# A post-norm attention and feed-forward layer on eight cores: a new order of all engines where the two halves mix

## The chip, the cores and the metric

The kernel runs on the 8 cores of one Trainium2 chip. Each core takes one of the 8 sequences (2048 tokens of 512 numbers) and never talks to another core. The metric is the device time in microseconds of the slowest core. TensorE does the matmuls and writes PSUM; VectorE and ScalarE read PSUM and SBUF; GpSimd reads SBUF; SyncE and ScalarE issue the DMAs. In the rows PE is TensorE, PEld its weight loads, DVE is VectorE, ACT is ScalarE, POOL is GpSimd, SP is SyncE.

## The reference, cut to what matters

```python
q = softmax(x @ Wq, axis=-1)          # over the 512 columns
k = softmax(x @ Wk, axis=-2)          # over the 2048 tokens
v = x @ Wv
ctx = (k.T @ v) / sqrt(32)
y = (q @ ctx) / 512
x = layernorm(x + y @ Wo + bo)        # first norm, gives x1
w = int4_quantised(kernel)
x = layernorm(x + x @ w + bias + (x @ a) @ b)   # second norm; a, b have rank 16
```

All is fp32. The layer norms have no gain and no offset, eps is 1e-5.

## The kernel before, in words

A core's 2048 tokens are 16 tiles of 128. Each fp32 operand of a matmul is split in a high and a low piece, and a product takes three matmuls per chunk of 128 (high x high, high x low, low x high), so 12 matmuls of 128x512 for one tile (`product`, L839). The feed-forward weight is exact in one piece, so it takes 8 matmuls and one for the low-rank part.

There is one function `walk` (L65) that calls named steps in one written order. Every engine runs `walk` with its own table of steps and so issues its own instructions in that order. Each engine's queue is in order; semaphores tie the engines. The order of the work is therefore written by hand, and moving a step moves it on every engine that has a part in it.

The first 139 us load and split weights, form K and its column maxima, form Q tiles 0 to 11 and G = x.T exp(K). The product M (the 512x512 matrix `attn` that stands for everything between q and y @ Wo + bo) follows. Then comes the stretch that the change is about. Its steps are, with s or t the tile:

- `A(s)`, on PE: 12 matmuls, q tile times `attn`, into one of four PSUM banks. A(s) waits for y_sum of tile s-4.
- `Y(s)`: DVE adds the residual (L783), takes the moments (L776, L778); POOL turns the variance into 1/std by an add and a power (L449, L451).
- `N1(s)`: DVE subtracts the mean and multiplies by 1/std (L790). The result is x1, kept in `rows`.
- `W1(s)`: DVE transposes x1 in 32x32 blocks (L711); ScalarE issues its store to DRAM. `L1(s)`: SyncE issues four loads that bring it back turned, into a ring of 8 (`x1_raw`).
- `T(s)`: ScalarE makes the high piece of turned x1 (L591), POOL the low piece (L471). `TP` does the same for q tiles (L547, L466 on POOL for tiles from 11 on).
- `U(t)`, for even t, on PE: 8 matmuls that form the low-rank product of tiles t and t+1. It needs the low pieces of both. `Uhigh(t)` on ScalarE (L524) and `Ulow(t)` on DVE (L611) split it.
- `F(t)`, on PE: 8 matmuls of the feed-forward (L980), then one with the low-rank pieces (L984), which waits for `Ulow`. F(t) waits for z_sum of tile t-3.
- `Z(t)`: as Y, for the second norm (L795, L776, L778, then L455 and L457 on POOL). `N2(t)`: DVE makes -mean/std (L822), ScalarE normalises (L598), SyncE stores the output. For the last tile both halves of the 512 columns go separately (`Zhalf`) and DVE normalises (L819).
- `Q(q)`, `Qx(q)`, `W(q)`, `L(q)`: the last four q tiles (12 to 15) are formed among A(0) to A(3), with a row maximum (L704), an exponential (L542), a block transpose (L711), a store and loads.

In one round s of the mixed loop the order before is A, Y, U if it is the first, T(s-3), F, U and Uhigh of the next pair, Q and its softmax, Z of the tile fed before, Ulow, N1, W1, N2, L1. F runs in rounds 6, 8, 9, 10, 12, 13 and 14. After round 15 only U, F, Z, N2 and the last T are left. Q tiles and x1 tiles share one ring of two turned buffers (`block_turned`).

Of the kernel before, what the change touches and what calls it, by code (L numbers as in the profile page):

```python
# [43 lines left out]
RING = 3  # L44
WV, WO = 0, 1
# [19 lines left out]
def walk(do):  # L65
# [61 lines left out]
    for j in range(TILES):  # L127
# [32 lines left out]
    softmax(TILES - LATE - 1)  # L160
# [3 lines left out]
    def feeds(s):  # L164

        return s >= LATE + 2 and s % 4 != 3

    t = 0
    shown = 0
    for s in range(TILES):  # L170
# [3 lines left out]
        ends = shown < t
        if feeds(s) and t == 0:
            step("U", t)
        if s >= 3:
            step("T", s - 3)
        if feeds(s):
            step("F", t)  # L180
            t += 1

        pair = None
        if s == TILES - 1:
            pair = t + t % 2
        elif t > 0 and t % 2 == 0 and feeds(s + 1):
            pair = t
# [3 lines left out]
        if q < TILES:  # L191
            step("Q", q)
            softmax(q)
        elif q < TILES + 3:
            step("TP", q - 3)
            if q == TILES:
                turned(q)
        if ends:
            step("Z", shown)
        if pair:  # L200
            step("Ulow", pair)
        step("N1", s)
        if t == 0 and feeds(s + 1):
            step("Uhigh", t)
            step("Ulow", t)
        step("W1", s)
        if ends:
            step("N2", shown)
            shown += 1
        step("L1", s)  # L210

    paired = pair
    turned_at = {TILES - 8: TILES - 3, TILES - 7: TILES - 2, TILES - 5: TILES - 1}
    for t in range(t, TILES):
        pair = t + 1 if t % 2 == 1 and paired < t + 1 < TILES else None
        if pair:
            step("U", pair)
            step("Uhigh", pair)
        if t > shown:
            step("Z", t - 1)  # L220
        if pair:
            step("Ulow", pair)
        if t in turned_at:
            step("T", turned_at[t])
        step("F", t)
        if t > shown + 1:
            step("N2", t - 2)
    step("Zhalf", 0)
    step("N2", TILES - 2)
# [4 lines left out]
def build(nc, x, xT, Wq, Wk, WvTo, bo, kernel, a6, b6, out):  # L234
# [4 lines left out]
    with ctx:  # L239
# [3 lines left out]
        def sem(name):  # L243
# [57 lines left out]
        keys = sb("keys", [P, TILES, D], fp32, early)  # L301
        wk32, wq32 = keys[:, 0:CH, :], keys[:, TILES - CH:TILES, :]
# [7 lines left out]
        attn = sb("attn", [P, 2, CH, D], fp32r)  # L310

# [8 lines left out]
            a_psum y_sum y_stats y_mean y_var y_rstd x1_ready x1T_high x1T_low blocks_turned f_psum z_sum z_stats  # L320
            z_mean z_var z_rstd z_shift out_ready last_ready vop_high vop_low vo_psum vo_high vo_low wk_high wk_low
# [9 lines left out]
        stored = sem("stored")  # L331
        turned_stored = [sem(f"turned_stored{i}") for i in range(2)]
# [16 lines left out]
        def _(sp):  # L349
# [46 lines left out]
            def L(t):  # L396
# [5 lines left out]
                load(turn(t, False), raw[:, t % 2, :], raw_loaded[t % 2])  # L402

            def L1(t):
# [5 lines left out]
                load(turn(t, True), x1_raw[:, t % X1_RAW, :], x1_loaded[t % X1_RAW])  # L410
# [5 lines left out]
        def _(pool):  # L416
# [30 lines left out]
            def Y(t):  # L447
                pool.wait_ge(S["y_mean"], t + 1)
                tt(stats1[:, t, 1:2], stats1[:, t, 1:2], eps[:, :], ALU.add).then_inc(S["y_var"], 1)  # L449
                pool.wait_ge(S["y_var"], t + 1)  # L450
                tt(stats1[:, t, 2:3], stats1[:, t, 1:2], half_neg[:, :], ALU.pow).then_inc(S["y_rstd"], 1)  # L451

            def Z(t):
                pool.wait_ge(S["z_mean"], t + 1)
                tt(stats2[:, t, 1:2], stats2[:, t, 1:2], eps[:, :], ALU.add).then_inc(S["z_var"], 1)  # L455
                pool.wait_ge(S["z_var"], t + 1)
                tt(stats2[:, t, 2:3], stats2[:, t, 1:2], half_neg[:, :], ALU.pow).then_inc(S["z_rstd"], 1)  # L457

            def Zhalf(h):
                if h == 1:  # L460
                    Z(TILES - 1)
# [567 lines left out]
```

## Time and profile before

| | |
|---|---|
| median of 3 runs | 265.78 us (263.87 to 285.16) |
| the profiled execution | 264.52 us |
| its span, first to last instruction | 262.4 us (slowest core; the others 259.7 to 262.1) |
| outside the span | 2.1 us |
| busy in the span | PE 248.0, DVE 190.6, ACT 109.9, POOL 79.2 us |
| mean granted TensorE clock | 0.986 to 0.999 of full speed |

The span is one core's. The busy time of an engine is a sum over its instructions; matmuls overlap by pipelining, so the distance from one start to the next tells their pace (0.23 us for 128x512), not the duration printed. In a row of the timeline the brackets hold the idle time of the engine just before the instruction and what ended it.

### The profile page before, as it was taken

How to read it: one execution, taken by the hardware profiler on the slowest of the kernel's cores; microseconds unless marked ns; L12 is line 12 of the kernel's file. 1: busy time of each engine (PE TensorE's matmuls, PEld its weight loads, DVE VectorE, ACT ScalarE, POOL GpSimd, SP SyncE). 2: the span in 40 equal slices, each digit the busy share in tenths (PEclk: the TensorE clock that was granted, in tenths of full speed). 3: DMA queues.
4: the chain of work that ended last, by engine and by line, in shares of the span. 5: the costliest groups of instructions: out<-in, count | busy, mean ns of one | idle time of the engine just before them, and what ended most of it. 6: DMA issues, size and time to landing. Idle time of an engine off the chain costs nothing.

```text
span 262.4 us, 3343 instructions; the slowest of 8 cores (259.7 to 262.4 us)
## 1 busy us (share of the span) xinstructions
PE 248.0 (95%) x1097; PEld 200.0 (76%) x1097; DVE 190.6 (73%) x336; ACT 109.9 (42%) x201; POOL 79.2 (30%) x115
## 2 busy tenths in 40 slices
PE   4999999999999999999999999999799997998991
PEld 1488888888888888888888888888688876886780
DVE  0463678794575698777737558779888998999974
ACT  1462565423565556677623232223222142143542
POOL 1000025000051233332300001245756446446732
PEclk9999999999999999999999999999999999999999
DMA  6999998421004224122211113557644445454334
GB/s 153 275 322 280 329 273 277 151 83 42 0 0 132 70 80 120 60 75 69 81 40 42 41 40 119 160 158 212 177 141 130 109 163 168 100 173 161 120 122 160
DMA packets 32369, 35.48 MB, mean 135 GB/s; under 512 B 3328, under 2 KB 19840, under 8 KB 32352
## 3 DMA queue, kind: packets, MB, share of 16 engines
q1 hardware_dynamic: 27744, 26.88, 35.8%
q10 hardware_dynamic: 4608, 8.39, 8.5%
q8 instruction: 9, 0.15, 0.2%
q14 instruction: 8, 0.07, 0.1%
HBM read 22.68 MB, written 12.58 MB: 134 GB/s over the span
## 4 chain that ended last, share of the span: by engine, by line
PE 67%; DVE 23%; issue 4%; POOL 3%; DMA 2%; POOLq 0%; DVEq 0%
PE bank L844 14%; PE bank L846 14%; PE bank L845 14%; DVE moments L776 6%; PE bank L909 6%; PE bank L908 6%; PE bank L910 6%; DVE rows L790 5%; DVE rows L783 3%; DVE rows L795 3%; PE bank L864 3%; DMA keys<-in_WvTo 2%; DVE ffn L711 2%; PE bank L980 1%; POOL stats L451 1%
## 5 line engine op out<-in xcount | busy, mean ns | idle before, releaser
L445 POOL TENSOR_TENSOR keys<-keys,kmax 128x512 f32<-128x512 f32 x16 | 20.8, 1299 | 57.8 <-DVE xnp L611 24.1
L980 PE MATMUL bank<-wk,xp 128*128 128x512 f32 (+1 forms) x136 | 32.1, 379 | 0.0
L980 PEld LDWEIGHTS bank<-wk,xp 128*128 128x128 f32 x136 | 24.3, 188 | 4.8
L598 ACT ACTIVATE rows<-rows,stats 128x512 f32<-128x512 f32 x15 | 12.2, 817 | 34.4 <-DVE stats L822 34.4
L844 PE MATMUL bank<-attn,xp 128*128 128x512 f32 x64 | 25.3, 396 | 0.0
L845 PE MATMUL bank<-attn,xp 128*128 128x512 f32 x64 | 25.3, 395 | 0.0
L846 PE MATMUL bank<-attn,xp 128*128 128x512 f32 x64 | 25.3, 395 | 0.0
L844 PE MATMUL bank<-wq,xp 128*128 128x512 f32 x64 | 25.2, 394 | 0.0
L542 ACT ACTIVATE exp_q<-bank,q_negmax 128x512 f32<-128x512 f32 x16 | 11.0, 688 | 33.8 <-DVE q_negmax L704 31.1
L846 PE MATMUL bank<-wq,xp 128*128 128x512 f32 x64 | 25.0, 390 | 0.0
L844 PE MATMUL bank<-wk,xp 128*128 128x512 f32 x64 | 24.9, 389 | 0.0
L845 PE MATMUL bank<-wk,xp 128*128 128x512 f32 x64 | 24.9, 389 | 0.0
L846 PE MATMUL bank<-wk,xp 128*128 128x512 f32 x64 | 24.9, 389 | 0.0
L845 PE MATMUL bank<-wq,xp 128*128 128x512 f32 x64 | 24.9, 389 | 0.0
L449 POOL TENSOR_TENSOR stats<-stats,eps 128x1 f32<-128x1 f32 x16 | 3.7, 234 | 65.1 <-DVE stats L778 65.1
L776 DVE BATCH_NORM_STATS2 moments<-rows 128x6 f32<-128x512 f32 x31 | 21.5, 695 | 1.1
L471 POOL TENSOR_TENSOR xp<-keys,xp 128x512 fp32r<-128x512 f32 x16 | 20.6, 1285 | 0.0
L505 ACT ACTIVATE keys<-bank 128x512 f32<-128x512 f32 x16 | 9.5, 596 | 22.7 <-PE bank L846 22.7
L591 ACT ACTIVATE xp<-keys 128x512 fp32r<-128x512 f32 x16 | 10.0, 624 | 21.4 <-DVE ffn L711 21.4
L790 DVE TENSOR_SCALAR rows<-rows,stats 128x512 f32<-128x512 f32 x16 | 15.8, 986 | 3.3 <-POOL stats L451 3.1
L908 PE MATMUL bank<-ekp,xnp 128*128 128x512 f32 x44 | 17.1, 389 | 0.0
L909 PE MATMUL bank<-ekp,xnp 128*128 128x512 f32 x44 | 17.1, 389 | 0.0
(126 smaller groups left out, 554.5 us busy)
## 6 DMA issues: line engine op xcount, KB each, us to landing
turned<-ffn ACTq DMA_DIRECT2D x32, 256.0 KB, 2.0
rows<-in_x SPq DMA_DIRECT2D x16, 256.0 KB, 11.9
ffn<-turned SPq DMA_DIRECT2D x64, 64.0 KB, 2.2
keys<-turned SPq DMA_DIRECT2D x64, 64.0 KB, 2.2
out_dram<-rows SPq DMA_DIRECT2D x16, 256.0 KB, 2.1
rows<-in_xT SPq DMA_DIRECT2D x3, 1024.0 KB, 17.7
keys<-in_WvTo SPq DMA_DIRECT2D x4, 512.0 KB, 7.6
keys<-in_Wk SPq DMA_DIRECT2D x1, 1024.0 KB, 12.6
```

Of the source, the lines that this page charges most:

```text
L445: tt(keys[:, j, :], keys[:, j, :], kshift[:, :], ALU.subtract).then_inc(S["k_shifted"], 1)
L471: tt(by_chunk(xp[:, t, LO, :]), by_token(x1_raw[:, t % X1_RAW, :]), by_chunk(xp[:, t, HI, :]).bitcast(fp32), ALU.subtract).then_inc(S["x1T ...
L598: nc.scalar.activation(rows[:, t, :], rows[:, t, :], identity, bias=stats2[:, t, 3:4], scale=stats2[:, t, 2:3]).then_inc(S["out_ready"], 1)
L776: V.bn_stats(place, v).then_inc(seen, 1)
L790: V.tensor_scalar(rows[:, t, :], rows[:, t, :], stats1[:, t, 0:1], stats1[:, t, 2:3], ALU.subtract, ALU.mult).then_inc(S["x1_ready"], 1)
L844: mm(bank, left(HI, c), right(HI, c), start=c == 0, stop=False)
L845: mm(bank, left(HI, c), right(LO, c), start=False, stop=False)
L846: last = mm(bank, left(LO, c), right(HI, c), start=False, stop=c == CH - 1)
L908: mm(SUMS[c][:, :], high, ekp[k][:, HI, :], start=j == 0, stop=False)
L909: mm(SUMS[c][:, :], high, ekp[k][:, LO, :], start=False, stop=False)
L910: last = mm(SUMS[c][:, :], low, ekp[k][:, HI, :], start=False, stop=end)
L980: mm(bank[:, part], xp[:, t, piece, chunk(c)], ffn[:, HI, c, part], start=c == 0 and piece == HI, stop=False)
```

## The change

It has five parts.

1. The loop over s is written anew, with tables that say in which round each tile is fed (FED), and where T, TP and L stand. F(0) moves from round 6 to round 7, and the seven fed rounds are 7, 8, 9, 11, 12, 14 and 15 (before: 6, 8, 9, 10, 12, 13, 14). In a round, U and Uhigh of an even tile now stand ahead of A, F stands behind A; Z of the tile fed the round before and Ulow stand ahead of Y. N1(s-1) stands at the head of round s; W1(s-1) follows Z, or follows Y(s) when round s-1 fed nothing.
2. N1 goes from DVE to ScalarE as an activation with scale 1/std and bias -mean/std, like N2. DVE makes -mean (one 128x1 instruction behind the moments), POOL multiplies it by 1/std (a third 128x1 instruction). Z gets the same two in the place of L822.
3. x1 tiles get their own ring of four turned buffers and four semaphores; q tiles keep the ring of two.
4. The low pieces become steps of their own, TPlow and Tlow, so that POOL and DVE may do them elsewhere than ScalarE does the high ones. TP(13), TP(14), TP(15) move from rounds 4, 5, 6 to rounds 8, 9, 11. Qx of q tiles 11 to 15 moves one round later.
5. Buffers of the G stage (`xnp`, `ekp`) now share memory with the new ring.

```diff
 X1_RAW = 8
 RING = 3
+X1_TURNED = 4
+FED = (None,) * 7 + (0, 1, 2, None, 3, 4, None, 5, 6)
+TURNED_AT = (None,) * 3 + (0, 1, None, 2, 3, None, 4, 5, 6, 7, 8, 9, 10)
+TP_AT = (9, 10, 11, 12, None, None, None, None, 13, 14, None, 15, None, None, None, None)
+L_AT = (11, 12, 13, None, None, None, 14, None, None, 15) + (None,) * 6
+LATE_TURNED_AT = {7: 11, 8: 12, 9: 13, 10: 14, 11: 15}
...
+    def short(s):
+        return s >= LATE and FED[s] is None
+    for s in range(TILES + 1):
+        q = s + TILES - LATE
+        f = FED[s] if s < TILES else None
+        before = FED[s - 1] if s > 0 else None
+        low_rank = f is not None and f % 2 == 0
+        if s > 0:
+            step("N1", s - 1)
+        if s <= LATE:
+            step("Qx", q - 1)
+        if low_rank:
+            step("U", f)
+            step("Uhigh", f)
+        if before is not None:
+            step("Z", before)
+        if low_rank:
+            step("Ulow", f)
+        if s == TILES:
+            step("U", before + 2)
+            step("Uhigh", before + 2)
+            step("T", LATE_TURNED_AT[before + 1])
+        if s > 0 and not short(s - 1):
+            step("W1", s - 1)
+            step("L1", s - 1)
+        if s == TILES:
+            step("Ulow", before + 2)
+            step("Tlow", LATE_TURNED_AT[before + 1])
+            step("N2", before)
+            break
+        if TP_AT[s] is not None:
+            step("TP", TP_AT[s])
+        if TURNED_AT[s] is not None:
+            step("T", TURNED_AT[s])
+            if before is not None:
+                step("Tlow", TURNED_AT[s])
+        if before is not None:
+            step("N2", before)
         step("A", s)
         step("Y", s)
...
+        if s <= LATE:
+            step("W", q - 1)
+        if L_AT[s] is not None:
+            step("L", L_AT[s])
+        if s > 0 and short(s - 1):
+            step("W1", s - 1)
+            step("L1", s - 1)
+        if TP_AT[s] is not None:
+            step("TPlow", TP_AT[s])
+        if TURNED_AT[s] is not None and before is None:
+            step("Tlow", TURNED_AT[s])
+        if f is not None:
+            step("F", f)
+        if q < TILES:
+            step("Q", q)
+
+    first = FED[TILES - 1] + 1
+    for t in range(first, TILES):
+        pair = t + 1 if first < t < TILES - 1 and t % 2 == 1 else None
         if pair:
             step("U", pair)
             step("Uhigh", pair)
+        step("F", t)
+        if t == first:
+            continue
+        step("Z", t - 1)
         if pair:
             step("Ulow", pair)
+        if t in LATE_TURNED_AT:
+            step("T", LATE_TURNED_AT[t])
+            step("Tlow", LATE_TURNED_AT[t])
+        step("N2", t - 1)
     step("Zhalf", 0)
-    step("N2", TILES - 2)
     step("Zhalf", 1)
     step("N2", TILES - 1)
...
+            def normaliser(stats, t, mean, var, rstd):
+                pool.wait_ge(mean, t + 1)
+                tt(stats[:, t, 1:2], stats[:, t, 1:2], eps[:, :], ALU.add).then_inc(var, 1)
+                pool.wait_ge(var, t + 1)
+                tt(stats[:, t, 2:3], stats[:, t, 1:2], half_neg[:, :], ALU.pow).then_inc(rstd, 1)
+
+            def shift_of(stats, t, negmean, rstd, shift):
+                pool.wait_ge(negmean, t + 1)
+                pool.wait_ge(rstd, t + 1)
+                tt(stats[:, t, 3:4], stats[:, t, 3:4], stats[:, t, 2:3], ALU.mult).then_inc(shift, 1)
...
+            def N1(t):
+                act.wait_ge(S["y_shift"], t + 1)
+                nc.scalar.activation(rows[:, t, :], rows[:, t, :], identity, bias=stats1[:, t, 3:4],
+                                     scale=stats1[:, t, 2:3]).then_inc(S["x1_ready"], 1)
...
+            def negative_mean(stats, t, mean, negmean):
+                dve.wait_ge(mean, t + 1)
+                V.tensor_scalar(stats[:, t, 3:4], stats[:, t, 0:1], -1.0, None, ALU.mult).then_inc(negmean, 1)
...
-            def N1(t):
-                dve.wait_ge(S["y_rstd"], t + 1)
-                V.tensor_scalar(rows[:, t, :], rows[:, t, :], stats1[:, t, 0:1], stats1[:, t, 2:3],
-                                ALU.subtract, ALU.mult).then_inc(S["x1_ready"], 1)
```

## Rows read from the trace of the kernel before

**Rows 1.** Busy time by stretch, slowest core; the columns are named in the first line.

```profile
core 1: us, PE busy (x) PEld busy (x) DVE busy (x) ACT busy (x) POOL busy (x), PEclk, DMA share, GB/s
160.00:170.00 10.00, 10.00 (x45) 8.09 (x44) 8.72 (x17) 2.83 (x6) 1.21 (x3) 1.00 0.54 166
...
180.00:190.00 10.00, 8.46 (x41) 6.70 (x40) 8.53 (x14) 2.74 (x5) 6.84 (x8) 1.00 0.67 185
```

**Rows 2.** Timeline of PE: start us, duration us, engine, line, what [idle before <-releaser].

```profile
184.75 1.10 PE L962 MATMUL bank<-xp,a_pieces 128*96 128x256 f32 x8
185.69 1.98 PE L980 MATMUL bank<-wk,xp 128*128 128x512 f32 x8
189.22 0.50 PE L984 MATMUL bank<-b_pieces,wq 96*128 96x512 f32 x1 [1.54 <-DVE wq L611]
...
197.22 1.10 PE L962 MATMUL bank<-xp,a_pieces 128*96 128x256 f32 x8
198.16 0.40 PE L844 MATMUL bank<-attn,xp 128*128 128x512 f32 x1
...
200.96 2.00 PE L980 MATMUL bank<-wk,xp 128*128 128x512 f32 x8
...
218.17 0.50 PE L984 MATMUL bank<-b_pieces,wq 96*128 96x512 f32 x1 [1.72 <-DVE wq L611]
...
238.11 0.50 PE L984 MATMUL bank<-b_pieces,wq 96*128 96x512 f32 x1 [1.13 <-DVE wq L611]
...
249.24 1.15 PE L962 MATMUL bank<-xp,a_pieces 128*96 128x256 f32 x8 [0.43 <-POOL xp L471]
...
252.28 2.00 PE L980 MATMUL bank<-wk,xp 128*128 128x512 f32 x8
...
254.35 1.12 PE L980 MATMUL bank<-wk,xp 128*128 128x256 f32 x8
```

**Rows 3.** Timeline of DVE: one N1 early, the round of the first stall, the end.

```profile
161.17 0.50 DVE L790 TENSOR_SCALAR rows<-rows,stats 128x512 f32<-128x512 f32 x1
...
187.22 1.49 DVE L790 TENSOR_SCALAR rows<-rows,stats 128x512 f32<-128x512 f32 x1 [0.93 <-POOL stats L451]
188.74 0.42 DVE L611 TENSOR_TENSOR wq<-bank,wq 16x256 fp32r<-16x256 f32 x1
189.19 0.71 DVE L711 STREAM_TRANSPOSE ffn<-rows 128x512 f32<-128x512 f32 x1
189.94 0.75 DVE L783 SCALAR_TENSOR_TENSOR rows<-bank,q_recip,rows 128x512 f32<-128x512 f32 x1
190.72 0.69 DVE L776 BATCH_NORM_STATS2 moments<-rows 128x6 f32<-128x512 f32 x1
191.45 0.18 DVE L778 BATCH_NORM_AGGREGATE stats<-moments 128x2 f32<-128x6 f32 x1
...
254.55 0.75 DVE L795 SCALAR_TENSOR_TENSOR rows<-bank,w_scale,rows 128x512 f32<-128x512 f32 x1 [0.33 <-PE bank L984]
...
259.37 0.55 DVE L819 TENSOR_SCALAR rows<-rows,stats 128x512 f32<-128x512 f32 x1 [0.93 <-POOL stats L457]
```

**Rows 4.** Timeline of POOL: one normaliser and the low piece behind it.

```profile
191.71 0.19 POOL L449 TENSOR_TENSOR stats<-stats,eps 128x1 f32<-128x1 f32 x1 [1.88 <-DVE stats L778]
191.98 0.55 POOL L451 TENSOR_TENSOR stats<-stats,half_neg 128x1 f32<-128x1 f32 x1
192.50 1.29 POOL L471 TENSOR_TENSOR xp<-keys,xp 128x512 fp32r<-128x512 f32 x1
```

**Rows 5.** Timeline of ACT: an N2, a T and a Uhigh in a row.

```profile
199.99 0.82 ACT L598 ACTIVATE rows<-rows,stats 128x512 f32<-128x512 f32 x1 [4.13 <-DVE stats L822]
200.71 0.62 ACT L591 ACTIVATE xp<-keys 128x512 fp32r<-128x512 f32 x1
201.23 0.45 ACT L524 ACTIVATE wq<-bank,one_rows 96x256 fp32r<-96x256 f32 x1
```

**Rows 6.** DMA issues of the page: KB each, median us to landing.

```profile
keys<-turned SPq DMA_DIRECT2D x64, 64.0 KB, 2.2
```

**Rows 7.** Busy time and clock on core 3; columns as in the first group.

```profile
218.00:220.00 2.00, 2.00 (x7) 1.53 (x6) 1.90 (x5) 1.22 (x2) 0.04 (x1) 0.50 0.52 171
```

More of the change, by code:

```diff
@@ L159, in walk @@
     step("Q", TILES - LATE - 1)
[L160 to L170, printed above, removed]
-        q = s + TILES - LATE
+    step("TP", TILES - LATE - 4)
+    step("TPlow", TILES - LATE - 4)
+    step("W", TILES - LATE - 2)
+    step("L", TILES - LATE - 2)
+    def short(s):
+        return s >= LATE and FED[s] is None
+    for s in range(TILES + 1):
+        q = s + TILES - LATE
+        f = FED[s] if s < TILES else None
[32 more added lines that the diff above has]
+            step("N2", before)
@@ L172, in walk @@
         step("A", s)
         step("Y", s)
[L174 to L187, printed above, removed]
+        if s <= LATE:
+            step("W", q - 1)
+        if L_AT[s] is not None:
+            step("L", L_AT[s])
@@ L190, in walk @@
             step("Uhigh", pair)
[L191 to L199, printed above, removed]
+        step("F", t)
+        if t == first:
+            continue
+        step("Z", t - 1)
         if pair:
             step("Ulow", pair)
[L202 to L227, printed above, removed]
+        if t in LATE_TURNED_AT:
+            step("T", LATE_TURNED_AT[t])
+            step("Tlow", LATE_TURNED_AT[t])
+        step("N2", t - 1)
     step("Zhalf", 0)
-    step("N2", TILES - 2)
     step("Zhalf", 1)
@@ L301, in build @@
         keys = sb("keys", [P, TILES, D], fp32, early)
+        xnp = [sb(f"xnp{i}", [P, 2, D], fp32r, early) for i in range(2)] + [wk[:, LO, 2:4, :]]
+        ekp = [sb(f"ekp{i}", [P, 2, D], fp32r, early) for i in range(2)] + [wk[:, LO, 0:2, :]]
         wk32, wq32 = keys[:, 0:CH, :], keys[:, TILES - CH:TILES, :]
@@ L310, in build @@
         attn = sb("attn", [P, 2, CH, D], fp32r)
+        x1_turned = [sb(f"x1_turned{i}", [P, D], fp32) for i in range(X1_TURNED)]
         banks = [ctx.enter_context(nc.psum_tensor(f"bank{i}", [P, D], fp32)) for i in range(8)]
@@ L331, in build @@
         stored = sem("stored")
+        x1_stored = [sem(f"x1_stored{i}") for i in range(X1_TURNED)]
         turned_stored = [sem(f"turned_stored{i}") for i in range(2)]
@@ L401, in L @@
                     sp.wait_ge(S["pT_low_pool"], t - 1 - POOL_FROM)
-                load(turn(t, False), raw[:, t % 2, :], raw_loaded[t % 2])
+                sp.wait_ge(turned_stored[t % 2], 16 * (t // 2 + 1))
+                load(t, raw[:, t % 2, :], raw_loaded[t % 2])
             def L1(t):
@@ L445, in E, with TPlow @@
                 tt(keys[:, j, :], keys[:, j, :], kshift[:, :], ALU.subtract).then_inc(S["k_shifted"], 1)
[L447 to L461, printed above, removed]
-            def TP(t):
+            def TPlow(t):
                 if t >= POOL_FROM:
@@ L467, in TP, with Tlow @@
                        ALU.subtract).then_inc(S["pT_low_pool"], 1)
-            def T(t):
+            def Tlow(t):
                 pool.wait_ge(S["x1T_high"], t + 1)
@@ L705, in Qx, with turn_blocks @@
                                 ).then_inc(S["q_max"], 1)
[L707 to L712 removed]
+            def turn_blocks(place, tile, turned_there):
+                V.transpose(place.rearrange("p (o c r) -> p c o r", o=QUADS, c=CH),
+                            tile.rearrange("p (c o r) -> p c o r", c=CH, o=QUADS)).then_inc(turned_there, 1)
             def W(t):
```

64 lines of the change are left out of this document (34 added, 30 removed).

## The prediction

> **What bounds the kernel now.** I read the busy time by stretch first. Up to 180 us PE is never idle: between 160 and 170 it is busy for 10.00 of 10 us although DVE is busy for 8.72; between 180 and 190 it falls to 8.46 [rows 1]. The reader is to see that PE is the bound and that something breaks it only where attention and feed-forward mix. So the next view is the timeline of PE, searched for gaps. After 140 us it has just four: 1.54 us ahead of the low-rank matmul of F(0), 1.72 ahead of that of F(4), 1.13 ahead of that of F(8), all released by a DVE line (Ulow), and 0.43 ahead of U(14), released by POOL's low piece [rows 2]. Third, the timeline of DVE at the first gap: DVE idles 0.93 us for POOL's 1/std, does N1 in 1.49 us, and only then Ulow [rows 3]. Ulow was held by an N1 that stands in front of it. That N1 took 0.50 us at 161 us [rows 3], when POOL did nothing.
>
> **What the gaps are worth.** The printed gaps are not all. A matmul that restarts takes a little longer than its pace, so I take the whole stretch. From U(0) at 184.75 to F(15) at 254.35 is 69.60 us. In it lie nine A, fifteen F and eight U. An A is 200.96 - 198.16 = 2.80 us, a U is 198.16 - 197.22 = 0.94, an F is 254.35 - 252.28 = 2.07 [rows 2]. The work is 9 x 2.80 + 15 x 2.07 + 8 x 0.94 = 63.77 us, so **5.8 us** of the stretch is not work. That is all the change can win here: it removes no matmul.
>
> **Part by part.**
>
> *N1 leaves DVE.* On DVE it costs 1.49 us in a round where POOL works and 0.50 where not [rows 3]; as an activation it is the form of N2, 0.82 us, and the next activation starts 0.72 after it [rows 5]. DVE's load of a round: Y is 0.78 + 0.73 up to the aggregate at 191.45, which takes 0.18; with the new -mean behind it, which must wait for that aggregate, I take 0.30 together, so 1.81. That -mean is a 128x1 instruction not in the trace; between 0.04 (only the wait) and 0.55 (POOL's power, the dearest 128x1 row) I take 0.12, as it is nearest to the 0.18 aggregate on the same engine. Z is the same 1.81, W1 0.71, Ulow 0.45 [rows 3]. A fed round then has 1.81 + 1.81 + 0.71 = 4.33 us of DVE, 4.78 with Ulow, against 2.80 + 2.07 = 4.87 of PE, 5.81 with U. A round without F has 2.52 against 2.80. Before, with Y and Z at 1.61, W1, L822 and an N1 of 0.50 to 1.49, the fed round had 4.5 to 5.5. So PE becomes the bound in every kind of round, by 0.3 to 1.0 us.
>
> *The round trip of N1 grows.* From the start of Y(s) to the end of the aggregate are 1.69 us. POOL follows in 0.1 to 0.25 us, its add to its power is 0.27 and the power 0.55 [rows 4]. The third instruction (-mean x 1/std) is not in the trace: 0.19 as the add at its cheapest, 0.55 as the power at the other end; I take 0.25 with its wait, nearest to the add, and 0.55 goes in the range. So the shift is there 1.69 + 0.1 + 0.27 + 0.55 + 0.25 = 2.9 us after Y starts, N1 has ended at 3.7, and W1 ends at 4.45. DVE's own work ahead of W1 in a fed round, Y and a Z that can start 2.07 later, ends at 3.9, so W1 hardly waits. The loop Y, N1, W1, next Y is 4.45 against 4.87 of PE: 0.4 us of slack.
>
> *U and Uhigh ahead of A, F behind it.* This is what takes the three Ulow gaps away. Uhigh(t) stands behind N1 on ScalarE: it starts at 3.7 after the Y of the round, takes 0.45, and Ulow ends at 4.7. The matmul that waits for it now comes after F (2.07), U (0.94), A (2.80) and eight of F's (1.84): 7.65 us. Slack 3 us. Tightest is F(0), with a round ahead of it that feeds nothing. A(6) ends at 184.75, Y(6) starts at 184.95, N1(6) ends near 188.6, Uhigh near 189.0, Ulow(0) near 189.4. PE does U(0), A(7) and eight matmuls, and asks at 184.75 + 0.94 + 2.80 + 1.84 = 190.3. Slack 0.9. The cover is A(7); without it the gap of 1.54 would stay. Y(7) queues behind this Ulow and starts 0.8 late, which costs PE nothing, as A waits only for a tile four back.
>
> *POOL's queue.* TP(13) to TP(15) and their 1.3 us leave rounds 4 to 6 and come to rounds 8, 9 and 11; POOL then has in round 9 two normalisers and two low pieces, 2 x 1.1 + 2 x 1.25 = 4.7 of 5.81 us. N1(9) is some 0.6 late, DVE falls 0.2 behind, PE nothing. The q tiles are wanted by A(13) at 214.7, some 17 us later. In the last phase POOL is the nearest to being the bound: per tile 1.1 + 1.25 = 2.35 us against 2.07 + 0.47 of PE. Walking the queue with these numbers gives Tlow(11) 0.7, Tlow(13) 0.4 and Tlow(15) 0.45 us ahead of U(10), U(12) and U(14). T(15) stands behind Uhigh(12) as before, but the gap of 0.43 at U(14) [rows 2] was POOL waiting for a DVE that ran behind PE there, which it no longer does. With a third POOL instruction of 0.55 these slacks go and U(12), U(14) wait 0.3 each.
>
> *Transport, SyncE, early rounds.* A tile's way out and back is a store, four loads at 2.2 us [rows 6] and the queues; x1(15) is out 4.8 us after A(15) ends, back by 11.5 and asked for at 14. L(15) now stands behind two output stores on SyncE, 10 us ahead of its use. The own ring and the late Qx cost nothing: three products, 8.4 us, lie between a Q and the Q that takes its bank, and cover the exponential. If that were wrong PE would show a gap before 176 us.
>
> *The end.* From Z(14) at 254.55 to the last normaliser at 259.37 [rows 3] is DVE, POOL, DVE. Z(14) is longer by the -mean, 0.2; L822 leaves from between the halves, 0.1. I count +0.2 us for the sum, 0 to 0.4 in the range.
>
> **A page against the rows.** At POOL's work N1 took 1.49 us on DVE, against 0.50 without and 0.82 for the same arithmetic on ScalarE [rows 3, 5]. The Trainium skill, "ScalarE: Activation LUTs", Rules for kernel authors, says of add and mul to use VectorE, not ScalarE. By that rule the move would lengthen each tile's chain (0.82 for 0.50) and win DVE only 0.5 us a tile; the row under load says 1.5. The same skill in "GPSIMD Engine Reference", Key points, says GpSimd shares its SBUF interfaces with VectorE instructions in a two-port mode; by that rule, this trace agrees.
>
> **Sum.** Span 262.4 - 5.8 + 0.2 = 256.8; 2.1 us lie outside it, so 258.9; I add 0.2 for U(12) and U(14), whose slacks are smaller than what I don't know of POOL's third instruction: **259.1 us**. The profiled execution (264.52) lies 1.3 us below the median of the runs (265.78) and 0.65 over the lowest; against the one the forecast is 2.0% less, against the other 2.5%.
>
> **Rivals.**
>
> 1. *POOL takes DVE's place* (the third instruction at 0.55 or more, low pieces at 1.5): per tile of the last phase 0.3 to 0.6 us more, so PE waits ahead of U(8) to U(14), 1 to 3 us in all: 260 to 262. For it: slacks of 0.4 against a price I bound only by a factor of three. Against: the rows of that phase are steady.
> 2. *The low-rank gaps stay in part*: Uhigh behind N1 on ScalarE replaces Ulow behind N1 on DVE. F(0) and one or two more wait 1 to 1.5 us: 261.5 to 263. Against: slack 3 us at all but F(0). A restart can also cost clock: after a gap of 1.7 us core 3 ran at 0.50 of full speed for 2 us [rows 7], the lower level of 1.2 GHz, so at least 1 us more per such gap, which DVE's lag hides now and nothing would then.
> 3. *Slower: the round trip of N1 sets the round.* Place: W1(s-1) on DVE waits for ScalarE, and Y(s) stands behind it. Let the trip be e longer than 3.7 us. The seven fed rounds then lose e - 0.4 each, and PE can let DVE lag some 3 us. PE starts to lose at e = 0.8, and the gain is gone at e = 1.7; at e = 2 the loss is 7 x 1.6 - 3 = 8 us, 267; at 2.5 it is 271. For it: three engines where there were two. Against: the bounds above give e at most 0.6.
> 4. *The change doesn't do what it says*: the gaps come of something else and Ulow was only last: 264 to 265.
>
> **How the numbers follow.** Forecast 0.62, rival 1 0.20, rival 2 0.09, rival 3 0.05, rival 4 0.04. The forecast's own range is 258.0 (a run as much below the profiled one as the lowest, the end at 0) to 260.0. The range of 8 in 10 takes in rival 1 and the lower part of rival 2: 258.0 to 262.3. A measurement of this kernel tells about 2% from no change. That line is 260.5 under the median and 259.2 under the profiled execution, so the forecast lies on its faster side narrowly: of its 0.62 some 0.50 is faster, of rival 1 some 0.06. Faster 0.56, same 0.39, slower 0.05.
>
> **What would show it.** No gap of PE over 0.3 us between 184 and 250 us, and 63.8 to 64.5 us from U(0) to F(15); L984 never released by L611. N1 on ScalarE at 0.82 us, its wait put down to POOL. POOL's third instruction 0.2 to 0.3 us. Tlow(13) and Tlow(15) ending within 1 us of U(12) and U(14). DVE under 8.9 us of 10 from 190 to 240. Wrong would make it: gaps ahead of L962 (rival 1), ahead of L984 (rival 2), DVE idle for ACT ahead of L711 in round after round (rival 3).

## The result, and the profile after

The changed kernel takes **0.9795 of the time before, 95% interval 0.9696 to 0.9894**: 259.77 to 260.56 us, where the kernel before took 263.87 to 267.08. It is faster, and whether by 2% stays open, as the interval holds that line. Seven of the ten runs of either kernel had a lower TensorE clock on some or all cores, which adds 17 to 20 us; the medians with those runs in are 278.25 and 283.09 us, and ratios here leave them out or compare like with like.

The lower clock lies ahead of the stretch that the change touches. Core 2 of the profiled execution shows it in the busy time by stretch (columns as in [rows 1]):

```profile
core 2: us, PE busy (x) PEld busy (x) DVE busy (x) ACT busy (x) POOL busy (x), PEclk, DMA share, GB/s
100.00:150.00 50.00, 50.00 (x192) 41.65 (x191) 31.54 (x56) 24.25 (x47) 12.91 (x10) 0.81 0.25 69
```

From 200 to 250 us the same core is at 1.00. Each kernel below is measured in two ways: the whole time beside the kernel before on the same chip, and **the stretch, from the start of A(4) to the start of F(15) on PE**. It holds the same matmuls in every kernel. Before it took 78.0 us on every core (core 5: 78.2). The changed kernel takes 72.8 to 74.4, by core: 73.6, 73.3, 73.5, 73.5, 72.8, 73.0, 74.4, 73.0.

Core 7 has a span of 257.0 us and a mean clock of 0.999. Its busy time by stretch, which answers to [rows 1]:

```profile
160.00:170.00 10.00, 10.00 (x44) 8.09 (x44) 7.58 (x17) 4.23 (x8) 1.41 (x6) 1.00 0.54 164
180.00:190.00 10.00, 10.00 (x48) 8.23 (x47) 7.54 (x17) 3.85 (x6) 5.34 (x11) 1.00 0.59 149
...
230.00:240.00 10.00, 9.56 (x49) 7.66 (x48) 8.34 (x19) 6.25 (x11) 7.70 (x17) 1.00 0.54 185
```

PE is full where it had lost 1.5 us, and loses 0.4 us in one stretch near the end. The timeline of PE on core 7 has the answers to [rows 2]: U(0), F(0), the low-rank matmul of F(0), U(10), U(12), F(14), F(15).

```profile
184.44 1.10 PE L988 MATMUL bank<-xp,a_pieces 128*96 128x256 f32 x8
...
188.19 2.00 PE L1006 MATMUL bank<-wk,xp 128*128 128x512 f32 x8
190.02 0.40 PE L1010 MATMUL bank<-b_pieces,wq 96*128 96x512 f32 x1
...
233.31 1.15 PE L988 MATMUL bank<-xp,a_pieces 128*96 128x256 f32 x8 [0.20 <-POOL xp L474]
...
238.82 1.16 PE L988 MATMUL bank<-xp,a_pieces 128*96 128x256 f32 x8 [0.24 <-POOL xp L474]
...
246.94 2.00 PE L1006 MATMUL bank<-wk,xp 128*128 128x512 f32 x8
...
249.00 1.12 PE L1006 MATMUL bank<-wk,xp 128*128 128x256 f32 x8
```

The gaps ahead of the low-rank matmuls of F(0) and F(4) and the one ahead of U(14) [rows 2] are gone. The one ahead of that of F(8) is gone on seven cores; core 6, the slowest in the stretch, keeps part of it:

```profile
233.46 0.49 PE L1010 MATMUL bank<-b_pieces,wq 96*128 96x512 f32 x1 [0.71 <-DVE wq L639]
```

New are gaps ahead of U(10) and U(12). The first is there on seven cores of eight, at up to 0.63 us, the second on all, at 0.23 to 0.27. The low-rank chain of F(0) on DVE, POOL and ACT of core 7, to set beside [rows 3], [rows 4] and [rows 5]:

```profile
184.64 0.75 DVE L816 SCALAR_TENSOR_TENSOR rows<-bank,q_recip,rows 128x512 f32<-128x512 f32 x1 [0.27 <-PE bank L872]
185.43 0.70 DVE L805 BATCH_NORM_STATS2 moments<-rows 128x6 f32<-128x512 f32 x1
186.16 0.18 DVE L807 BATCH_NORM_AGGREGATE stats<-moments 128x2 f32<-128x6 f32 x1
186.38 0.15 DVE L811 TENSOR_SCALAR stats<-stats 128x1 f32<-128x1 f32 x1
186.46 0.71 DVE L736 STREAM_TRANSPOSE x_turned<-rows 128x512 f32<-128x512 f32 x1
188.82 0.42 DVE L639 TENSOR_TENSOR wq<-bank,wq 16x256 fp32r<-16x256 f32 x1 [1.65 <-ACT wq L550]
```

```profile
186.42 0.19 POOL L479 TENSOR_TENSOR stats<-stats,eps 128x1 f32<-128x1 f32 x1 [1.64 <-DVE stats L807]
186.69 0.55 POOL L481 TENSOR_TENSOR stats<-stats,half_neg 128x1 f32<-128x1 f32 x1
187.38 0.19 POOL L486 TENSOR_TENSOR stats<-stats 128x1 f32<-128x1 f32 x1
```

```profile
187.61 0.82 ACT L619 ACTIVATE rows<-rows,stats 128x512 f32<-128x512 f32 x1 [1.46 <-POOL stats L486]
188.33 0.45 ACT L550 ACTIVATE wq<-bank,one_rows 96x256 fp32r<-96x256 f32 x1
```

Read from Y(6) at 184.64: N1 starts 2.97 us later, ends at 3.79, Ulow(0) ends at 189.24, and PE asks at 190.02. DVE idles 1.65 us for it and PE does not notice.

### The profile page after: what moved, and what is told of

It is laid out like the page before. It is cut to its first block, busy times and chain, and to the rows that moved or that the text cites. A ratio compares the mean times of both kernels' runs of the same rounds, so it can differ in the third digit from the quotient of the medians.

```text
span 276.3 us, 3417 instructions; the slowest of 8 cores (255.1 to 276.3 us)
## 1 busy us (share of the span) xinstructions
PE 266.6 (96%) x1097; PEld 217.7 (79%) x1097; DVE 179.1 (65%) x336; ACT 121.7 (44%) x217; POOL 83.5 (30%) x146
## 4 chain that ended last, share of the span: by engine, by line
PE 74%; DVE 7%; DMA 5%; POOL 5%; issue 3%; ACT 3%; SPq 1%; ACTq 0%; POOLq 0%; DVEq 0%
PE bank L870 16%; PE bank L872 16%; PE bank L871 16%; PE bank L935 6%; PE bank L936 6%; PE bank L934 6%; PE bank L1006 3%; DMA keys<-in_WvTo 2%; POOL xp L474 2%; DVE moments L805 2%; DVE x_turned L736 1%; POOL stats L481 1%; DMA turned<-x_turned 1%; PE bank L895 1%; SPq L410 1%
## 5 line engine op out<-in xcount | busy, mean ns | idle before, releaser
L870 PE MATMUL bank<-wk,xp 128*128 128x512 f32 x64 | 27.8, 435 | 0.1
L871 PE MATMUL bank<-wk,xp 128*128 128x512 f32 x64 | 27.7, 433 | 0.0
L872 PE MATMUL bank<-wk,xp 128*128 128x512 f32 x64 | 27.7, 433 | 0.0
L870 PE MATMUL bank<-wq,xp 128*128 128x512 f32 x64 | 27.2, 425 | 0.0
L872 PE MATMUL bank<-wq,xp 128*128 128x512 f32 x64 | 26.9, 420 | 0.0
L871 PE MATMUL bank<-wq,xp 128*128 128x512 f32 x64 | 26.8, 419 | 0.0
L619 ACT ACTIVATE rows<-rows,stats 128x512 f32<-128x512 f32 x16 | 13.0, 815 | 30.2 <-POOL stats L486 29.6
L479 POOL TENSOR_TENSOR stats<-stats,eps 128x1 f32<-128x1 f32 x32 | 6.1, 191 | 57.5 <-DVE stats L807 56.4
L670 DVE TENSOR_TENSOR kmax<-kmax,keys 128x512 f32<-128x512 f32 x15 | 10.4, 690 | 13.7 <-ACT keys L531 13.6
L936 PE MATMUL bank<-ekp,xnp 128*128 128x512 f32 x44 | 19.1, 433 | 0.0
L935 PE MATMUL bank<-ekp,xnp 128*128 128x512 f32 x44 | 19.1, 433 | 0.0
L934 PE MATMUL bank<-ekp,xnp 128*128 128x512 f32 x44 | 19.1, 433 | 0.0
```

The source lines that it names most:

```text
L619: nc.scalar.activation(rows[:, t, :], rows[:, t, :], identity, bias=stats1[:, t, 3:4], scale=stats1[:, t, 2:3]).then_inc(S["x1_ready"], 1)
L870: mm(bank, left(HI, c), right(HI, c), start=c == 0, stop=False)
L871: mm(bank, left(HI, c), right(LO, c), start=False, stop=False)
L872: last = mm(bank, left(LO, c), right(HI, c), start=False, stop=c == CH - 1)
L934: mm(SUMS[c][:, :], high, ekp[k][:, HI, :], start=j == 0, stop=False)
L935: mm(SUMS[c][:, :], high, ekp[k][:, LO, :], start=False, stop=False)
```

## The experiments

Each edit is given against the changed kernel unless it says otherwise. The table has those that take the parts of the change apart; the sections behind it have these and the rest, with what was expected and what follows. "Stretch" is over all eight cores. "Time" is the median of all runs beside that of the kernel before on the same chip, or the ratio. "New+" is the new order with T ahead of the store, as told below.

| run | order | N1 | shift of Z | stretch, us | time |
|---|---|---|---|---|---|
| before | old | DVE | DVE | 78.0 (one core 78.2) | |
| only N1 moved | old | ScalarE | DVE | 77.2 to 77.3 | 283.98 beside 284.46 |
| only Z's shift moved, own ring | old | DVE | POOL | 78.2 to 78.3 | 284.09 beside 284.46 |
| both, own ring | old | ScalarE | POOL | 74.4 to 75.6 | ratio 0.986 |
| order, N1 on DVE | new | DVE | POOL | 72.8 to 74.5 | 278.98 beside 284.46 |
| order, Z's shift on DVE | new | ScalarE | DVE | 78.1 to 79.7 | 287.84 (one run) beside 284.40 |
| changed kernel, again | new | ScalarE | POOL | 72.7 to 73.6 | 279.42 beside 284.46 |
| T ahead of the store | new+ | ScalarE | POOL | 72.06 | ratio 0.979, 0.980 |
| the same, N1 on DVE | new+ | DVE | POOL | 72.6 to 72.8 | 278.57 beside 284.26 |
| the same, Z's shift on DVE | new+ | ScalarE | DVE | 80.9 (one core 82.4) | 290.55 beside 284.40 |
| that, N2 later | new+ | ScalarE | DVE | 72.07 | 257.52 (one run) beside 264.28 |

### The changed kernel again, and its two halves

> The changed kernel once more, for a page of an undisturbed core. From A(4) to F(15) PE took 78.0 us on every core before and 72.8 to 74.4 on the undisturbed cores of the changed kernel; the work in it is 72.2. Expected: 72.8 to 74.4 again, gaps of PE only ahead of U(10) (0.2 to 0.6 us) and U(12) (0.2 to 0.3), both released by POOL; 259.8 to 260.6 us, 0.978 to 0.982 of the kernel before.

Measured: 72.7 to 73.6 us. The gap ahead of U(12) is there on all cores at 0.23 to 0.25 us, that ahead of U(10) on six at 0.21 to 0.64. The whole time was 279.42 beside 284.46, a ratio of 0.982, where 259.8 to 260.6 us had been expected.

One half, on the kernel before: N1 on ScalarE, its shift on POOL.

```diff
...
-                V.tensor_scalar(rows[:, t, :], rows[:, t, :], stats1[:, t, 0:1], stats1[:, t, 2:3],
-                                ALU.subtract, ALU.mult).then_inc(S["x1_ready"], 1)
+                nc.scalar.activation(rows[:, t, :], rows[:, t, :], identity, bias=stats1[:, t, 3:4],
+                                     scale=stats1[:, t, 2:3]).then_inc(S["x1_ready"], 1)
...
```

> Only part 2 of the change for the first norm: the old order, N1 on ScalarE. Theory (both parts are needed): in the old order W1(s) stands right behind Y(s) on DVE, so the longer trip of N1 (3.8 us from Y to W1) sets every round that feeds nothing (4.5 us of DVE for 2.8 of PE), DVE falls 3 us behind, and the gaps at F(0) and F(4) shrink but stay: A(4) to F(15) 75 to 76.5 us, 262 to 263.5 us. Rival A (taking N1 off DVE is all that counts): 73 us, 259.5 to 260.5. Rival B (the order is all that counts): 78 us, 264 to 266.

Measured: 77.2 to 77.3 us and a ratio of 0.997 (0.994 to 1.000). Gaps of 1.2, 1.6, 1.0 and 0.3 us stay, at F(0), F(4), F(8) and U(14). Nearly rival B, and less than my own theory: taking the 1 us instruction off the busiest vector engine wins 0.7 to 0.8 us of 78.

The other half: the new order, N1 on DVE at the head of W1. All else of the change stays, Z's shift on POOL too.

```diff
             def W1(t):
+                dve.wait_ge(S["y_rstd"], t + 1)
+                V.tensor_scalar(rows[:, t, :], rows[:, t, :], stats1[:, t, 0:1], stats1[:, t, 2:3],
+                                ALU.subtract, ALU.mult).then_inc(S["x1_ready"], 1)
...
```

> The new order, but N1 on DVE as before, placed right ahead of W1. Theory: DVE has 3.8 us in a round without F against 2.8 of PE and 4.7 to 5.6 in a fed one against 4.9 to 5.8, so it falls behind by 3 us up to F(0) and PE waits some 1 to 3 us in all: A(4) to F(15) 74 to 76 us, 261 to 263. Rival A (N1 off DVE is all that counts): 77 to 78 us, 264 to 266. Rival B (the order is all that counts): 73 us, 259.5 to 260.5.

Measured: 72.8 to 74.5 us, 278.98 beside 284.46. The gap ahead of U(12) is on all cores at 0.5, that ahead of U(10) on five at 0.3 to 0.4, and that of F(8) on two at 0.60 and 0.85. The rest of the change without the move of N1 does what the change does. And N1 on DVE is less dear, as the busy time by line of core 0 from 176 to 250 us shows (form, count | busy, mean ns):

```profile
L745 DVE TENSOR_SCALAR rows<-rows,stats 128x512 f32<-128x512 f32 x13 | 8.9, 688 | 0.5 <-POOL stats L481 0.3
```

688 ns beside a mean of 1095 for the same 13 tiles of the kernel before. The 1.49 us of [rows 3] was a price of the place: on core 1 before, six N1 that start within 0.3 us of one of POOL's low pieces took 1.35 to 1.51 us, four that start 0.6 us behind one took 0.94, and the other six 0.50 to 0.55.

### The gaps at U(10) and U(12): T ahead of the store

The timeline of all engines of the changed kernel, core 7, without the lines between, shows a loop:

```profile
217.74 0.71 DVE L736 STREAM_TRANSPOSE x_turned<-rows 128x512 f32<-128x512 f32 x1 [0.69 <-ACT rows L619]
...
218.49 0.33 ACTq L581 DMA_DIRECT2D turned<-x_turned  x1
218.86 0.63 ACT L614 ACTIVATE xp<-keys 128x512 fp32r<-128x512 f32 x1 [1.15 <-DVE x_turned L736]
...
219.57 1.30 POOL L474 TENSOR_TENSOR xp<-keys,xp 128x512 fp32r<-128x512 f32 x1 [1.48 <-ACT xp L614]
219.85 0.18 DVE L807 BATCH_NORM_AGGREGATE stats<-moments 128x2 f32<-128x6 f32 x1
...
220.83 0.19 POOL L479 TENSOR_TENSOR stats<-stats,eps 128x1 f32<-128x1 f32 x1
...
221.79 0.19 POOL L486 TENSOR_TENSOR stats<-stats 128x1 f32<-128x1 f32 x1
...
222.01 0.82 ACT L619 ACTIVATE rows<-rows,stats 128x512 f32<-128x512 f32 x1 [1.82 <-POOL stats L486]
...
222.86 0.71 DVE L736 STREAM_TRANSPOSE x_turned<-rows 128x512 f32<-128x512 f32 x1 [0.76 <-ACT rows L619]
```

W1(12), then its store, behind it T(8) on ScalarE, behind that Tlow(8) on POOL, behind that the normaliser of Y(13), whose moments had been ready for 0.8 us, then N1(13) and W1(13). T needs nothing of that W1; it only stands behind its store. From one W1 to the next are 5.1 us. The edit puts T ahead of W1 in rounds 9, 10, 12, 13 and 15, those that follow a fed one; this example is round 13:

```diff
+        early = s < TILES and s > 0 and not short(s - 1) and TURNED_AT[s] is not None and before is not None
+        if early:
+            step("T", TURNED_AT[s])
         if s > 0 and not short(s - 1):
             step("W1", s - 1)
...
         if TURNED_AT[s] is not None:
-            step("T", TURNED_AT[s])
+            if not early:
+                step("T", TURNED_AT[s])
```

> The changed kernel with T(s) ahead of the store of x1(s-1) in ScalarE's queue, rounds 9 to 15. Theory: a loop through the queues made the gaps at U(10) and U(12): W1 on DVE, its store on ScalarE, T behind it, Tlow on POOL, Y's normaliser behind that, N1, next W1, 4.9 us for a round of 4.87. With T ahead of the store the loop opens: no gap at U(10) and U(12), A(4) to F(15) 72.2 to 72.6 us on all cores, 259.2 to 259.8 us. Rival (POOL's own load makes them, 2.35 of 2.54 us per tile): both gaps stay, 72.8 to 74.4 us, 259.8 to 260.6.

Measured: 72.06 or 72.07 us on all eight cores, with no gap of PE. The ratio is 0.9786 (0.9746 to 0.9826). DVE's waits on core 1 from 194 to 267 us, the changed kernel run again and this one (us in total, times, longest):

```profile
DVE x_turned L736 <- ACT rows L619: 4.0, 6, 1.2
```

```profile
DVE x_turned L740 <- ACT rows L623: 0.9, 2, 0.5
```

POOL's load is the same in both, 48.85 and 48.98 us of these 73, so the rival falls. Run again for its time:

> The changed kernel with T ahead of the store of x1(s-1) in ScalarE's queue, once more, for its time with an interval: no gap of PE from A(4) to F(15), 72.06 us on every core; 0.978 of the kernel before, 0.9 us or 0.3% under the changed kernel.

Measured: 72.06 or 72.07 us again, 257.99 to 258.88 us in whole, ratio 0.9799 (0.9769 to 0.9829). Against the changed kernel the totals can't tell the 0.7 to 2.3 us, by core, that the stretch shows. With N1 on DVE in that order:

> The new order with T ahead of the store, and N1 on DVE right ahead of W1. Theory A (the order is all, N1's engine is worth nothing once the turn loop is open): A(4) to F(15) 72.1 to 72.4 us, no gap over 0.1, as with N1 on ScalarE. Theory B (N1 on DVE costs DVE 0.6 to 1.5 us a round, which POOL's late start then passes on): a gap of 0.3 to 0.5 us ahead of U(12) stays and the stretch is 72.5 to 73.5.

Measured: 72.6 to 72.8 us, with one gap of 0.33 to 0.46 ahead of U(12) on every core, theory B at its lower end; 278.57 beside 284.26. N1 on ScalarE is worth **0.6 to 0.8 us** of the stretch, which the whole time can't tell.

### The second norm's shift

The edit takes -mean and the product away from Z and gives DVE back its instruction behind POOL's 1/std, in step N2.

```diff
             def N2(t):
...
+                dve.wait_ge(S["z_rstd"], t + 1)
+                V.scalar_tensor_tensor(stats2[:, t, 3:4], stats2[:, t, 0:1], -1.0, stats2[:, t, 2:3],
+                                       ALU.mult, ALU.mult).then_inc(S["z_shift"], 1)
...
```

> The changed kernel, with the shift of the second norm back on DVE (POOL 0.3 us less for each Z). Rival 1 of the prediction (POOL's third instruction makes the gaps at U(10) and U(12)): both gaps go, A(4) to F(15) 72.1 us. Theory (the loop of store, T, Tlow and Y makes the one at U(10)): that at U(10) stays on most cores at 0.2 to 0.6, that at U(12) goes or halves, 72.5 to 74.0.

Measured: 78.1 to 79.7 us, and 287.84 in its one run beside 284.40: slower than the kernel before. Both my expectations fell: the gap ahead of U(10) stays at 0.6 us, as the theory had it, but that ahead of U(12) grows to 1.3. The new order has N2 close behind Z, so DVE now waits for POOL there. Its waits on core 0:

```profile
DVE stats L850 <- POOL stats L481: 5.9, 9, 0.9
DVE x_turned L735 <- ACT rows L618: 3.7, 5, 1.4
```

The first line is new: 5.9 us in nine waits. The same edit on the kernel with T ahead:

> T ahead of the store, and for the second norm the shift made by one DVE instruction behind POOL's 1/std, as before the change (POOL has two instructions there again). Theory: PE has no gap left, so only the end can move: A(4) to F(15) 72.1 us, and from F(15) to the end 0.1 us less or nothing. Rival (POOL was near its bound): nothing changes in PE either, but N2 comes earlier; no time. Both: 0.980 of the kernel before, within 0.001 of T first alone.

Measured: 80.9 us (one core 82.4), gaps of 0.6 to 1.4 ahead of the low-rank matmuls and U from F(6) on, 290.55 beside 284.40. Is it the instruction or its place? N2 of all engines moved behind the next Y or Z:

```diff
-        if before is not None:
-            step("N2", before)
         step("A", s)
         step("Y", s)
+        if before is not None:
+            step("N2", before)
...
```

> T ahead of the store, the second norm's shift on DVE again, but N2 of every engine moved behind the next Y or the next Z. Theory (what cost 6 to 9 us was DVE waiting for POOL's 1/std right behind Z, and the gaps that made): 72.1 to 73 us from A(4) to F(15). Rival (the instruction on DVE itself, or POOL's shorter chain, costs it): 78 to 81 again.

Measured: 72.07 us, no gap, 257.52 us in its one run. The instruction is still on DVE, and the wait for L481 is gone from DVE's list. So the place of N2 cost the 9 us, not the instruction. The edit moves N2 on ScalarE and SyncE too; ScalarE still idles ahead of it (2.70 us before one on core 0), so I take DVE's wait for the cause, which was not tried by itself.

### What the parts give in the old order

The old `walk` in the changed kernel, with N1 on ScalarE, both shifts on POOL and the own ring:

> The old order of all engines in the changed kernel: N1 on ScalarE, both norms' shifts on POOL, own ring for x1. Theory (the order is what wins): A(4) to F(15) 77 us with gaps at F(0), F(4), F(8), as with N1 alone moved (77.25), 0.997 of the kernel before. Rival (the second norm's shift on POOL is what wins, in either order): under 75 us, 0.99.

Measured: 74.4 to 75.6 us; ratio 0.9864 (0.9825 to 0.9903). My theory fell: the old order reaches about two thirds of the gain. The gaps at F(4) and F(8) are gone, that at F(0) stays at 1.2 to 1.8 and that at U(14) at 0.3 to 1.5. On core 0:

```profile
188.48 0.50 PE L1001 MATMUL bank<-b_pieces,wq 96*128 96x512 f32 x1 [1.19 <-DVE wq L630]
...
245.33 1.16 PE L979 MATMUL bank<-xp,a_pieces 128*96 128x256 f32 x8 [0.34 <-POOL xp L465]
```

So Z's shift alone, in the old order:

> The old order, N1 on DVE, x1 in its own ring, and for the second norm -mean on DVE and the product on POOL. Theory A (the two moves off DVE add up: 0.75 for N1, 2.7 for the shift): 75.2 to 75.6 us from A(4) to F(15), 0.989 to 0.991 of the kernel before. Theory B (they win only together, as each alone leaves DVE waiting for POOL in the round): 77 to 78 us, 0.996 to 1.000.

Measured: 78.2 to 78.3 us, 284.09 beside 284.46: theory B in the time. N1 alone gives 0.7 to 0.8, the shift alone nothing, both 2.4 to 3.6. DVE's waits on core 0 say in part why. With the shift alone N1 still waits for POOL, 3.1 us in four waits as before. With N1 alone DVE waits 2.6 us for POOL's 1/std in L822's place and 9.2 us for ScalarE's N1 ahead of W1; with both, the first is gone and the second is 7.4. N1 alone was run without the own ring, so a share of the ring in the old order is not ruled out.

Then one move in the old order, N1, W1 and L1 of tile s-1 behind Y(s):

```diff
...
-        step("N1", s)
+        if s > 0:
+            step("N1", s - 1)
...
-        step("W1", s)
+        if s > 0:
+            step("W1", s - 1)
...
```

> The run before with one move: N1, W1 and L1 of tile s-1 stand in round s, behind Y(s), instead of N1, W1 and L1 of tile s. U, F, Z, Ulow, T and TP stay where they were. Theory A (what hurts is an N1 and W1 in the round of their own Y, DVE waiting for POOL and ScalarE behind it): gaps at F(0), F(4), F(8) go, 72.1 to 73.5 us, 0.98 of the kernel before. Theory B (U a whole A ahead of its F is what wins): the gaps stay, 76 us or more.

Measured: 78.7 to 81.3 us, 267 us in its fastest run: slower than before. The number is theory B's, the reason is neither theory's. ScalarE's waits on core 0 name it:

```profile
ACT xp L611 <- DMA keys<-turned: 26.7, 10, 3.8
```

T(s-3) now comes two rounds behind W1 of its tile and waits for the transport, which no T in the kernel before or after did (a few TP did). The new order's table of T stands four rounds behind or more in the late rounds for this. Whether Y and N1 apart would have won with T moved too stays open.

### Cover, slack and the other details

F ahead of A again, on the kernel with T ahead (`step("F", f)` moved in front of `step("A", s)`):

> The new order with T ahead of the store, but F stands ahead of A in each fed round, as before the change. Theory (A(7) is the cover of the low-rank chain of F(0)): Ulow(0) ends 4.6 us after A(6), PE asks 2.8 us after it: a gap of 1.3 to 1.6 us ahead of the low-rank matmul of F(0), up to 0.5 at F(4) and F(6), A(4) to F(15) 73.4 to 74.5. Rival (the place of U and Ulow was enough): no gap, 72.1.

Measured: 86 to 89 us, 294.59 beside 284.26. Gaps of 1.92, 1.92, 2.07 and 2.07 us stand at the low-rank matmuls of F(0), F(2), F(4), F(6), where 1.3 to 1.6 had been expected at F(0) and at most 0.5 behind it. My sum for F(2) to F(6) kept an F in front of U that this order puts ahead of A; without it PE asks 2.8 us after A's end in all four rounds and Ulow comes at 4.7, so 1.9 is right for all. The four gaps are 8 us and those at F(8), U(10) and U(12), which come back, 1.1 more; the rest of the 14 to 17 us is restarts and the clock. Core 6 from the second gap on:

```profile
200.00:202.00 2.00, 0.08 (x2) 0.01 (x1) 1.41 (x5) 1.69 (x3) 1.84 (x4) 1.00 0.38 97
202.00:204.00 2.00, 2.00 (x5) 1.61 (x6) 0.68 (x1) 0.92 (x3) 1.70 (x3) 0.54 0.92 276
204.00:206.00 2.00, 2.00 (x7) 1.52 (x7) 0.00 (x0) 0.42 (x1) 0.00 (x0) 0.60 0.14 46
```

F(0) a round earlier (FED with 0 in round 6):

> The changed kernel with F(0) in round 6 as before, U(0) ahead of A(6); the other fed rounds stay. Theory (F a step later is needed because Tlow(1) stands behind Y(4) on POOL): Tlow(1) ends at 183.4 where A(5) ends at 181.6, so PE waits 1.8 us ahead of U(0); A(4) to F(15) 74.6 to 76. Rival (the step later is worth nothing): no gap at U(0), 72.8 to 74.4.

Measured: 74.1 us on seven cores, 74.7 on one, a little under what was expected; 281.18 beside 284.40, and this on core 0:

```profile
204.29 1.16 PE L988 MATMUL bank<-xp,a_pieces 128*96 128x256 f32 x8 [1.78 <-POOL xp L474]
```

The gap has the forecast size. U(10) has none and U(12) has one on one core only (0.25); probably the lost 1.8 us let the loop catch up, which no run shows by itself. A ring of two for turned x1 (`X1_TURNED = 2`):

> The changed kernel with the ring of turned x1 at two buffers instead of four. Theory (the ring is worth nothing: a store lands 2 us after it is issued, the buffer is wanted two tiles, 6 us or more, later): 72.8 to 74.4 us as with four. Rival (W1 waits for the store two back): DVE idle ahead of W1 put down to DMA, over 75 us.

Measured: 72.8 to 74.0 us, 279.42 beside 284.40. Four buffers are worth nothing that shows.

Idle copies ahead of N1, one and three, on the kernel with T ahead (here three):

```diff
                 act.wait_ge(S["y_shift"], t + 1)
+                for i in range(3):
+                    nc.scalar.activation(scratch[i][:, :], bo_all[:, :], copy)
```

> The new order with T ahead of the store, and one idle copy of 128x512 on ScalarE ahead of every N1 (its result is used nowhere): the trip from Y to W1 is 0.6 us longer. Forecast's slack of 0.4 us a round and 3 us in all: the fed rounds lose 0.2 each, PE nothing: A(4) to F(15) 72.1 to 72.3. Rival (the rounds are as tight as the trip): 0.6 us in each of seven fed rounds less nothing, 75 to 76.

> As the run before, with three idle copies ahead of every N1: the trip is 1.7 us longer. By the prediction's third rival (it costs from 0.8 us on, seven rounds lose 1.3 each, 3 us are free): 72.1 + 6 = 78 us; counted round by round, with the 0.94 of U(t) as slack in half of them: 4 us, 76. Rival (ScalarE has room, the trip is off the path): under 73.

Measured: 73.5 to 74.3 us with one, 87.6 to 88.8 with three (294.99 beside 284.26). One copy brings the gaps at U(10) and U(12) back on all cores and that at F(8) on five, so the slack of a round is under 0.6 us, and three cost 16 us where I had 4 to 6. DVE's waits on core 4 with three:

```profile
DVE x_turned L743 <- ACT rows L626: 13.6, 9, 2.2
DVE wq L646 <- ACT wq L555: 9.3, 7, 3.2
```

PE's gaps there sum to some 11 us. The clock fell to half behind two of the three largest (0.50 from 194 to 196 and from 238 to 240 us) and not behind the third (1.00 from 222 to 226).

## Why the prediction was right or wrong

*What bounds it, and what the gaps are worth*: right. The forecast was 5.8 us of stretch that is not work. With every gap gone the stretch is 72.06, so 5.9 us; the changed kernel wins 3.6 to 5.2 of them.

*The forecast time* of 259.1 us lies 0.7 to 1.5 under the runs at full clock (259.77 to 260.56), and the ratio of 0.9795 is the 2.0% of the text. The median over all runs, 278.25, lies outside the stated range of 258.0 to 262.3. The step that failed there is the base of the sum, "Span 262.4": I took the 264.5 and 265.8 us before as the time of the kernel and put the one run of 285.16 at nothing. In ten runs seven were like it (282.68 to 285.16), and so were seven of the changed kernel (277.44 to 291.86); the traces of such runs have a clock of 0.81 ahead of the stretch, in the old order and the new. So the change has no part in it that shows. That the gain came near its forecast is in part luck: it hangs on the place of Z's wait, which the sum did not weigh (below), and the step below on POOL's queue was mis-sized.

*U and Uhigh ahead of A, F behind*: right, and the numbers to 0.2 us. N1(6) was to end at 188.6 and ended 3.79 us after Y(6) (forecast 3.7); slack at F(0) was to be 0.9 and was 0.8. The cover is A(7), as the run without it shows. The forecast slack of 3 us at all but F(0) did not hold at F(8): there core 6 has a gap of 0.71 us behind Ulow, a part of rival 2, with DVE waiting 0.72 us for N1 ahead of the W1 in front of that Ulow.

*The new 128x1 instructions*: right. Y is 1.82 us on DVE with its -mean at 0.15, and the product on POOL is 0.19 to 0.2.

*POOL's queue*: the place of the term, U(12), was right, U(14) has no gap, and U(10) was not in it. I had 0.7 us in hand at U(10) and 0.4 at U(12) and put 0.2 us in the sum; the gaps and what they bring cost 0.7 to 2.3 us by core. The step that failed is "N1(9) is some 0.6 late, DVE falls 0.2 behind, PE nothing": I followed each lateness one round and did not close the loop from W1 over its store, T, Tlow and the next Y, which took 5.1 us beside the 4.87 of a fed round. Rival 1 had these places, the lower end of its time, and the wrong reason: POOL's third instruction is cheap, and POOL's load is unchanged where the gaps are gone.

*N1 leaves DVE* was told as what makes PE the bound. It is not: the new order does that nearly as well with N1 on DVE, and N1's engine is worth 0.6 to 0.8 us. I took its 1.49 us from one order into another; there it costs 0.69 on average.

*Z's shift* I costed as +0.2 us at the end and looked no further. The end did not move (8.0 us from F(15) to the last instruction, 8.05 before), but the new order as written hangs on this move: with the wait for 1/std back on DVE the changed kernel loses 5 us and is slower than before. Moving N2 a step later does as well as this move (72.07 us beside 72.06, both with T ahead). "L822 leaves from between the halves" was the smallest part of what it leaves.

*Rival 3*, the trip of N1: the mechanism is real and my price too low. It begins below 0.6 us, not at 0.8, and at 1.7 us it costs 16 us, not 6, as Ulow waits for the same late queue (9.3 us of DVE's waits) and the clock falls after some of its gaps. The early rounds had no gap, as forecast.

*The page against the rows.* The Trainium skill, "ScalarE: Activation LUTs", Rules for kernel authors, says to use VectorE for add and mul. With the order given, 0.69 us on VectorE and 0.82 on ScalarE agree with it in the price of one instruction, and the stretch is still 0.6 to 0.8 us shorter with N1 on ScalarE. The price of the instruction and the queue that it stands in are two things.

## What to carry to other kernels

A small instruction that waits for another engine's result can cost its whole queue the wait; ask of each such instruction what stands right in front of it, and put work of the same queue between, or let the engine that makes the result finish it. Price a moved step together with what will run beside it in the new place, since its duration and its wait both belonged to the old one. Where a lateness of a few tenths looks harmless, follow the queues until the loop closes and compare its length with the round's.

## What the runs showed of the hardware

After a gap of PE of 1.9 us the granted clock stood near half, 1.2 of 2.4 GHz, for the next 3 to 4 us in some cases and not in others. With F ahead of A, core 6 had 1.00 after the first gap and 0.54 and 0.60 after the second, of the same length; core 0 had 0.80 and 0.50 after the first:

```profile
208.00:210.00 2.00, 2.00 (x8) 1.62 (x8) 0.00 (x0) 0.00 (x0) 0.00 (x0) 0.80 0.53 142
210.00:212.00 2.00, 2.00 (x6) 1.52 (x6) 0.00 (x0) 0.00 (x0) 0.00 (x0) 0.50 0.48 123
```

From the low-rank matmul of F(0) to that of F(2) are 14.40 us on core 0 and 12.86 on core 1, whose clock stayed at 1.00. So the fall costs 1.5 us, and a gap of 1.9 us with it some 3.5. "TensorE: Matmul & The Clock Gate" of the Trainium skill, Part 1: The HAM clock gate, tells of a gate that idle time closes; these rows agree in that the clock fell behind gaps.

The clock of 0.81 is another thing, as PE was busy without a gap. In the traces read it ended by 180 us, ahead of A(4): 0.81 from 100 to 150 us and 1.00 from 200 to 250 on the same core, with the new order and with the old (the run with only N1 moved). In one run without a trace (291.86 us) two cores had a mean clock of 0.82 over the whole span, so there it must have lasted nearly throughout. The same page, Seeing it yourself, tells of a limiter that takes the whole die to 13/16 of the clock. Here cores 2 and 3 of a die had 0.81 from 100 to 150 us and cores 0 and 1 of it 1.00 in the same execution; the measurement decides.
